# Three hops of an attention-weighted graph layer: other lags and another order of the engines' operations, sums announced in halves, a ring of eight products

## What was changed

The operations of a step are put into functions of their own, which take a lag, and each engine calls them in another order. In the first hop the product is now at lag 2, attention at lag 4, the weighted sum at lag 8, the updates at lags 8 and 9; in the later hops they are at 0, 2, 5 and 6, and 6 and 7. `rt`, `mask` and `low` get eight places in place of four; `rt` and `mask` now lie in the space of `agg`, which is free during a hop. The weighted sum of a group is announced in two halves of two tiles, one for each bank, and VectorE updates each half on its own, with its own load of two column numbers. VectorE's types and mask are made one behind the other under one wait. The loop's arithmetic is the same.

```diff
-                rt = tensor(ctx, f"rt{hop}", [P, UNROLL, GROUP, WIDE])
+                rt = spare[:, 0:rt_words].rearrange("p (u t w) -> p u t w", u=RING, t=GROUP)
+                mask = spare[:, rt_words:rt_words + mask_words].bitcast(BF16).rearrange("p (u t q) -> p u t q", u=RING, t=GROUP)
...
+                def update(s, lag, half):
+                    if s.live(lag):
+                        e, g2 = s.e, s.slot(lag, 2)
+                        q = load_sections(s, mybir.EngineType.DVE, at_wide, (z.sections - 1) * WIDE, lag, 2 * half, 2)
+                        s.wait_ge((s_acc, lambda i: 2 * (i - lag) + half + 1), (s_fade, done(lag)))
+                        for t in (2 * half, 2 * half + 1):
+                            s.wait_ge((s_taken, lambda i: GROUP * (i - lag) + t))
+                            to = acc[:, bass.ds(q[t % 2], WIDE)]
+                            e.scalar_tensor_tensor(to, to, fade[:, g2, t:t + 1], bank[b_acc + half][:, t % 2 * WIDE:t % 2 * WIDE + WIDE],
+                                                   ALU.mult, ALU.add).then_inc(s_taken.h, 1)
...
                 def vector_hop(s):
...
+                    if first:
+                        product(s, 2)
+                        update(s, 9, 1)
+                        running(s, 6)
+                        types(s, 0)
+                        least(s, 5)
+                        update(s, 8, 0)
+                        falling(s, 6)
+                    else:
+                        running(s, 4)
+                        product(s, 0)
+                        update(s, 7, 1)
+                        falling(s, 4)
+                        update(s, 6, 0)
+                        least(s, 3)
...
+                def weigh(s, lag, half):
+                    if s.live(lag):
+                        s.wait_ge((s_ets, done(lag)), (s_taken, lambda i: GROUP * (i - lag) - 2 + 2 * half))
+                        for t in (2 * half, 2 * half + 1):
+                            mm = s.e.matmul(bank[b_acc + half][:, t % 2 * WIDE:t % 2 * WIDE + WIDE], weight_t[:, s.slot(lag, 2), t, :],
+                                            rt[:, s.slot(lag, RING), t, :], start=True, stop=True)
+                        mm.then_inc(s_acc.h, 1)
 
                 def tensor_hop(s):
...
+                    if first:
+                        turn_weights(s, 7)
+                        weigh(s, 8, 0)
+                        turn_products(s, 2)
+                        keys(s, 3)
+                        weigh(s, 8, 1)
+                        relate(s, 0)
+                        attend(s, 4)
+                    else:
+                        turn_products(s, 0)
+                        weigh(s, 6, 1)
+                        turn_weights(s, 4)
+                        weigh(s, 5, 0)
+                        keys(s, 1)
+                        attend(s, 2)
...
                 def scalar_hop(s):
...
+                    scalar_idx(s, others, idx, s_rt, 2)
+                    if first:
+                        tanh(s, 3)
+                        copy_relations(s, 1)
+                        fading(s, 7)
+                        copy_weights(s, 6)
+                        exponents(s, 5)
+                        copy_products(s, 1)
+                    else:
+                        copy_relations(s, 0)
+                        exponents(s, 4)
+                        copy_products(s, 1)
+                        fading(s, 5)
+                        copy_weights(s, 5)
+                        tanh(s, 2)
```

More of the change, by code:

```diff
@@ L652, in first_idx, with scalar_idx, load_sections @@
                 e.activation(idx[:, b, :], others[:, b * BATCH * GROUP:(b + 1) * BATCH * GROUP], ACT.Copy).then_inc(s_copy_idx.h, 1)
[L654 to L658, removed]
+        def scalar_idx(s, others, idx, s_free, lag=0):
+            if s.i > lag and s.live(lag) and (s.i - lag) % BATCH == 0:
+                s.wait_ge((s_free, done(lag + 1)))
+                s.e.activation(idx[:, ((s.i - lag) // BATCH - 1) % (RING // BATCH), :],
+                               others[:, bass.ds(s.at(lambda i: GROUP * (i - lag + RING - BATCH)), BATCH * GROUP)], ACT.Copy)\
                     .then_inc(s_copy_idx.h, 1)
-        def load_sections(s, e_type, at_section, most, lag):
+        def load_sections(s, e_type, at_section, most, lag, first=0, count=GROUP):
             _, values = nc.values_load_multi_w_load_instructions(
-                at_section[0:1, bass.ds(s.at(lambda i: GROUP * (i - lag)), GROUP)], engines=[e_type],
+                at_section[0:1, bass.ds(s.at(lambda i: GROUP * (i - lag) + first), count)], engines=[e_type],
                 min_val=0, max_val=most, skip_runtime_bounds_check_because="a count of sections")
@@ L1736, in gnn_two_layers @@
                 tile_low = tensor(ctx, f"tile_low{hop}", [P, 2, GROUP])
-                low = tensor(ctx, f"low{hop}", [P, UNROLL, GROUP + 1])
+                low = tensor(ctx, f"low{hop}", [P, RING, GROUP + 1])
                 fall = tensor(ctx, f"fall{hop}", [P, 2, GROUP])
@@ L1745, in gnn_two_layers @@
                 square = qt[:, :].rearrange("p (t d) -> p t d", d=z.D)
+                windows = 16 * GROUP if first else 16 * (GROUP + 1)
                 def sync_hop(s):
@@ L1756, in sync_hop @@
                         else:
[L1757 to L1760, removed]
+                            of = kept(rel_kept, s, 0)
+                            s.wait_ge((s_rt, done(UNROLL)), apart=True)
@@ new lines, in sync_hop @@
+                            s.e.dma_start(rel[:, g4, :], of).then_inc(s_row[g4].h, 16)
+                    if s.live(2):
+                        g4, g8 = s.slot(2, UNROLL), s.slot(2, RING)
+                        q = load_sections(s, mybir.EngineType.SP, at_column, (z.sections - 1) * P, 2)
+                        if not first:
+                            of = kept(mask_kept, s, 2)
+                            s.wait_ge((s_min, done(2 + UNROLL, GROUP)), apart=True)
+                            s.e.dma_start(mask[:, g8, :, :].rearrange("p t q -> p (t q)"), of).then_inc(s_win[g4].h, 16)
+                        s.wait_ge((s_att, done(2 + UNROLL)))
@@ L1761, in sync_hop @@
                         for t in range(GROUP):
                             s.e.dma_start(window[:, g4, t, :], qt[:, bass.ds(q[t], P)]).then_inc(s_win[g4].h, 16)
[L1763 to L1767, removed]
@@ L1769, in vector_hop @@
-                def vector_hop(s):
[L1770 to L1828, removed]
@@ L1867, in scalar_hop @@
-                def scalar_hop(s):
-                    e = s.e
-                    if s.live(4):
-                        s.wait_ge((s_et, done(4)), (s_acc, done(6)))
-                        e.activation(weight_t[:, s.slot(4, 2), :, :].rearrange("p t d -> p (t d)"), bank[b_et][:, :], ACT.Copy).then_inc(s_ets.h, 1)
-                    if s.live(2):
-                        s.wait_ge((s_kw, done(2)), (s_att, done(4)))
-                        e.activation(right[:, s.slot(2, 2), :], bank[b_kw][:, :], ACT.Tanh).then_inc(s_th.h, 1)
-                    scalar_idx(s, others, idx, s_rt)
-                    if s.live(1):
-                        s.wait_ge((s_rtt, done(1)), (s_kw, done(3)))
-                        e.activation(rtt[:, s.slot(1, 2), :], bank[b_rtt][:, :], ACT.Copy).then_inc(s_rts.h, 1)
-                    if not first and s.live(0):
-                        g2, g4 = s.slot(0, 2), s.slot(0, UNROLL)
-                        s.wait_ge((s_row[g4], ring_count(0, UNROLL, 32)), (s_rt, done(2)))
-                        e.activation(bank[b_rel + g2][:, :], rel[:, g4, :], ACT.Copy).then_inc(s_copied.h, 1)
-                    if first and s.live(1):
-                        g2, g4 = s.slot(1, 2), s.slot(1, UNROLL)
-                        s.wait_ge((s_rt, done(1)), (s_keep[g4], ring_count(1 + UNROLL, UNROLL, 32)))
-                        e.activation(rel[:, g4, :], bank[b_rel + g2][:, :], ACT.Copy).then_inc(s_copied.h, 1)
-                    if s.live(3):
-                        g2, g4 = s.slot(3, 2), s.slot(3, UNROLL)
-                        s.wait_ge((s_low, done(3)), (s_et, done(5)))
-                        for t in range(GROUP):
-                            e.activation(weight[:, g2, t, :], att[:, g2, t, :], ACT.Exp, scale=-1.0, bias=low[:, g4, t + 1:t + 2]).then_inc(s_exp.h, 1)
-                        s.wait_ge((s_fall, done(3)), (s_taken, done(5, GROUP)))
-                        e.activation(fade[:, g2, :], fall[:, g2, :], ACT.Exp).then_inc(s_fade.h, 1)
@@ new lines, in sync_hop @@
+                    if first and s.live(5):
+                        g4, g8 = s.slot(5, UNROLL), s.slot(5, RING)
+                        rel_to, mask_to = kept(rel_kept, s, 5), kept(mask_kept, s, 5)
+                        s.wait_ge((s_copied, done(5)), (s_oht, done(5)))
+                        s.e.dma_start(rel_to, rel[:, g4, :]).then_inc(s_keep[g4].h, 16)
```

(127 more changed lines are left out.)

46 lines of the change are left out of this document (10 added, 36 removed).

## The computation

```python
rel = edge_emb[edge_type]
agg = entity_emb
for _ in range(3):                      # the hops
    h, t = agg[head], agg[tail]
    left = h @ q_w
    right = tanh(rel * t @ k_w)
    att = sum(left * right, axis=1)
    e = exp(att - segment_max(att, head)[head])
    w = e / segment_sum(e, head)[head]
    summed = segment_sum(w[:, None] * rel * t, head)
    agg = summed / maximum(segment_sum(1, head), 1)[:, None]
    agg = agg / maximum(norm(agg), 1e-12)
    out = out + agg + entity_emb
```

## Baseline

| what | value |
|---|---|
| device time, median of 3 | 9269.54 us (9264.42 to 9278.97) |
| profiled execution, its time and its span | 9289.94 us and 9288.0 us |
| busy: TensorE, VectorE, ScalarE, GpSimd | 7197.4, 6265.0, 6206.8, 6399.8 us |
| gathers of the hops: count, busy, mean of one | 4992, 4712.5 us, 944 ns |
| granted TensorE clock, whole program | 0.909 |

### Profiler output for the unedited kernel

How to read it: one execution, slowest core, us unless ns; L and a number is a source line. 1 busy time by engine, 2 the same in 40 slices (tenths; PEclk the granted TensorE clock), 3 DMA queues, 4 the chain that set the end, 5 groups by cost and what they waited for, 6 DMA issues and landing times. The chain is left out here.

```text
span 9288.0 us, 246972 instructions
## 1 busy us (share of the span) xinstructions
PE 7197.4 (77%) x47197; PEld 5416.1 (58%) x47197; DVE 6265.0 (67%) x27819; ACT 6206.8 (67%) x15860; POOL 6399.8 (69%) x6756
## 2 busy tenths in 40 slices
PE   3677677777699999999997777777776877777775
PEld 2555555555466666666665555665664655566564
DVE  5788888886666666666666666666665666666666
ACT  0588888887466666555565777777775777777774
POOL 4777777776366666666665777777775777777774
PEclk8677877876799999999998999999998999999998
DMA  3222222223377777777776666666666666666665
GB/s 78 53 54 53 53 54 53 54 54 55 90 206 204 205 207 204 198 201 202 201 203 159 184 184 184 184 184 184 184 184 136 188 185 184 184 183 185 183 185 118
DMA packets 1390850, 1403.18 MB, mean 151 GB/s; under 512 B 239511, under 2 KB 1066680, under 8 KB 1390136
## 3 DMA queue, kind: packets, MB, share of 16 engines
q1 hardware_dynamic: 1173398, 951.42, 33.7%
q0 software_dynamic: 216064, 444.28, 21.9%
q10 hardware_dynamic: 876, 2.56, 0.1%
HBM read 888.87 MB, written 183.76 MB: 115 GB/s over the span
## 5 line engine op out<-in xcount | busy, mean ns | idle before, releaser
L622 POOL DMA_INDIRECT tails<-node_rows,idx x4992 | 4712.5, 944 | 2024.0 <-issue 1537.3
L1778 DVE SCALAR_TENSOR_TENSOR acc<-acc,fade,banks 128x129 f32 x4992 | 1724.3, 345 | 1258.4 <-PE banks L1863 864.8
L1863 PE MATMUL banks<-rt,weight_t 128*128 128x129 f32 x9984 | 1429.4, 286 | 755.3 <-DVE acc L1778 722.0
L622 POOL DMA_INDIRECT l_rows<-in_x_dram,l_idx x1664 | 1596.2, 959 | 531.8 <-issue 473.0
L1863 PEld LDWEIGHTS banks<-rt,weight_t 128*128 128x128 f32 x9984 | 1231.0, 193 | 993.4 <-issue 981.9
L1871 ACT ACTIVATE weight_t<-banks 128x512 f32<-128x512 f32 x1248 | 745.5, 597 | 1517.6 <-PE banks L1850 1387.4
L1891 ACT ACTIVATE weight<-att,low 128x128 f32<-128x128 f32 x4992 | 1591.1, 396 | 17.5 <-DVE low L1814 12.3
L1796 DVE TENSOR_TENSOR rt<-banks,tails 128x512 f32<-128x512 f32 x1248 | 862.3, 691 | 942.3 <-DMA tails<-node_rows,idx 690.1
L1843 PE MATMUL banks<-right,window 128*128 128x128 f32 x9984 | 1406.3, 285 | 0.3 <-DVE tile_low L1784 0.2
L1784 DVE CUSTOM_DVE_ANT_0 att<-banks,mask 128x128 f32<-128x128 f32 x4992 | 1240.3, 286 | 129.4 <-PE banks L1843 124.9
L1854 PE MATMUL banks<-rtt,k_sb 128*128 128x512 f32 x2496 | 1309.6, 607 | 1.4 <-ACT rtt L1878 1.4
(11 more groups left out here) (314 smaller groups left out, 9357.6 us busy)
## 6 DMA issues: line engine op xcount, KB each, us to landing
window<-qt SPq DMA_DIRECT2D x4992, 64.0 KB
rel<-rel_kept SPq DMA_DIRECT2D x832, 256.0 KB
rows_in<-tile_rows SPq DMA_DIRECT2D x416, 256.0 KB
rel_kept<-rel SPq DMA_DIRECT2D x416, 256.0 KB
mask<-mask_kept SPq DMA_DIRECT2D x832, 128.0 KB
tails<-node_rows,idx POOLq DMA_INDIRECT x4992
mask_kept<-mask SPq DMA_DIRECT2D x416, 128.0 KB
l_rows<-in_x_dram,l_idx POOLq DMA_INDIRECT x1664
```

Source lines behind the costliest of these rows:

```text
L622: e.indirect_dma_start(out=rows[:, g, t, :], out_offset=None, in_=of, in_offset=bass.IndirectOffsetOnAxis(ap=idx[:, b, first + t:first + t ...
L1778: e.scalar_tensor_tensor(to, to, fade[:, g2, t:t + 1], bank[b_acc + t // 2][:, t % 2 * WIDE:t % 2 * WIDE + WIDE], ALU.mult, ALU.add).then_ ...
L1863: mm = e.matmul(bank[b_acc + t // 2][:, t % 2 * WIDE:t % 2 * WIDE + WIDE], weight_t[:, s.slot(4, 2), t, :], rt[:, s.slot(4, UNROLL), t, :] ...
```

## A guess before measuring

The prediction took GpSimd's gathers to bound the later two hops, and TensorE near its own pace plus waiting the first: 9270 - 170 (less waiting) + 10 (drain) = 9110 us, with a range of 8970 to 9235.

## Measured

Run time went up by 4.3%.

The kernel after took 9669.15 us (median of 8 runs, 9659.59 to 9672.56), beside 9270.91 us before. The ratio is 1.0426, with a 95% interval of 1.0415 to 1.0438: 398 us slower. The forecast was 9110 us, faster.

What follows compares the result with a forecast made beforehand.

Steps and rivals of the forecast that it cites:

- The later two hops are bound by GpSimd and can only keep their time.: Second and third hop: GpSimd sets the pace; four gathers, 4.99 us a step, stay, so no gain there.
- The pause comes once in a turn of the first hop, and another order doesn't remove it.: First hop, every eight steps: TensorE waits 2.2 us for VectorE's product, VectorE up to 6.1 us for issue; this stays.
- 330 us with it hidden: First hop: gain if the pause were hidden as well, ending near 8950 us.
- doesn't hide it: First hop: the buffers of two places don't hide VectorE's pause from TensorE.
- TensorE's own pace in the first hop is 4.9 us a step, what lies between that and 5.81 is waiting, and this falls by 0.4 us a step, 170 us.: First hop, 416 steps: about half of 0.81 us of waiting a step goes, 0.4 us each, 170 us.
- 10 us of longer drain.: Longer pipelines cost a few more steps to drain, and VectorE loads column numbers twice a step: 10 us added.
- The way to the other side: VectorE's second load: first hop gains nothing, later hops lose 0.1 us on each of 832 steps, 9360 us; slower 0.09.

## Afterwards

### Why the prediction was wrong

The prediction was 9110 us, faster; the measured time is 9669.15 us.

**The main cause.** VectorE now stands still for 4.1 us in every turn of eight steps of the second hop, and at the new order's pace nothing makes this time up. The change made VectorE's loop body in the later hops longer, from 306 to 338 instructions, and at its new place the second hop's loop is fetched anew in every turn: the queue that carries instructions moves five packets a turn, where it moved none before. At the same time the new order gave VectorE a step of its own of 5.12 us, over the 4.99 us that GpSimd needs for the four gathers of a step. The second hop's gathers span 2349 us in place of 2077, 272 of the 398 us. That the pause costs this much here is shown: with VectorE's loop moved by 90 instructions (and that of the third hop by 128, which changed nothing there) the kernel took 9463.5 us, 206 us less. That it costs nothing where VectorE has slack is shown too: with the same pause put into the second hop of the old kernel, that one took 9284.46 us beside 9276.01, no difference. Behind the pause its steps take about 4.4 us. That the second load of column numbers takes the slack away is shown without a pause, where removing it gave back the whole 49 us of each later hop; with the pause it gave back 116 of the 272 us.

By my sum a turn of eight steps takes the larger of two times: the gathers' 8 x 4.99 = 39.9 us, or eight of VectorE's own steps and the pause. For the new order that is 8 x 5.12 + 4.1 = 45.1 us, and 45.4 was measured. For the old one with the pause it is at most 8 x 4.4 + 4.1 = 39.3 us, under the gathers, and 40.0 was measured.

Point by point:

- *The later two hops are bound by GpSimd and can only keep their time.* This is the step that failed. It held for the old order. It took the pace of the busiest engine for a floor that nothing else was near, and never summed VectorE's own step with the new register loads in it (5.12 us, over 4.99). The later hops lost 272 and 49 us.
- *The pause comes once in a turn of the first hop, and another order doesn't remove it.* Right as far as it went: 4.1 us before, 4.3 us after. But the prediction took it for a property of that hop and not of the place and length of VectorE's code, although a hop with a pause and two without stood in the same trace. So it could not see that 32 more instructions may bring the pause to another hop. Its price was sized too low as well: 160 us (330 us with it hidden less 170 without), where moving it away gives 204 us in the old kernel (9071.89 against 9276.01 us). Nor did "doesn't hide it" go far enough: TensorE's wait for the product in a turn rose from 2.2 to 4.1 us.
- *TensorE's own pace in the first hop is 4.9 us a step, what lies between that and 5.81 is waiting, and this falls by 0.4 us a step, 170 us.* This failed too. With the pauses in place the gathers of the first hop spanned 36 us more than before, and with them away in both orders the new one is better by 18 us, 0.04 us a step. With the pause moved away a step of the old order took 5.28 us (2197.5 / 416) in place of 5.81, so the pause and the clock that fell with it made 0.5 us of the difference. Most of the rest is TensorE's own work and not waiting: without pauses it was busy 989 of 1000 us in the old order and 986 in the new one, at the full clock and 5.2 us a step. The 4.9 us came from counting matmuls in a stretch of 5 us and was too low.
- *10 us of longer drain.* Outside the gathers it was 29 us.
- *The way to the other side: VectorE's second load of column numbers lengthens its step, the later hops lose 0.1 us a step, 9360 us.* The mechanism was there and its size without a pause nearly right: 0.12 us a step in the third hop. The first hop did gain nothing. With one load of four numbers in place of two, and no pauses, the kernel took 9080.85 us and the later hops 2077.5 us each, against 9179.79 us with two loads. What it missed was the pause of the second hop, and it got too small a chance.

**What stays open.** With one load of four numbers in place of two loads the new order's step is 4.88 us, and with the pause in the second hop the kernel took 9496.66 us. Of the 272 us, 156 stay. Why the step is not about 4.4 us, as in the old order, wasn't tried by itself. One candidate is the load: it takes 0.97 us here and 0.34 us in the old order, and without these 0.63 us the step would be 4.25 us by my estimate. Another is the order: the old one set the updates between the minima, under which their register work hides, while the new one puts two updates and their register work side by side. Further, that the pause comes when the loop body reaches a fourth piece of about 128 instructions is a rule inferred from the traces and my count of the instructions. The places were chosen by it, and it agrees with all 18 hop loops of the six kernels run here, five with the pause and thirteen without; how the engine keeps and replaces its pieces was not measured.

### What to carry to other kernels

Where a loop is fetched anew can be read in one look: a line for the instruction queue in the middle of a steady loop, and an engine that waits for "issue" once a turn, several microseconds at a time. Look for it before any work on the order inside the loop, and after each change count the instructions of the loop's body and see where it stands; moving it can be worth more than the change (204 us in the old kernel). And before a change adds register work to an engine that is not the bottleneck, sum that engine's own step: its distance from the bottleneck is what swallowed the pause in the old kernel.

### What the runs showed of the hardware that I had not expected

- The same 338 instructions of VectorE cost a pause of 4.1 us a turn at one place of the code and none at another; 90 instructions further on it was gone, and the kernel fell from 9669.15 to 9463.5 us. The instruction queue moved five packets of 8 KB a turn in the one case and none in the other.
- TensorE's granted clock fell with the pause: 0.94 in the second hop of the new kernel with it and 1.00 without it, 0.96 and 1.00 in that of the old one, and 0.95 and 1.00 in the old one's first hop.
- A load of column numbers into registers of VectorE took 0.34 us for four numbers in the old order, 0.53 us for two and 0.97 us for four in the new one. The 0.34 us stand in the new kernel as well, in its first part, which the change doesn't touch. VectorE's work beside the load isn't the reason: one load of two runs beside a product of 0.69 us and the other behind a small subtraction, and both take 0.53 us or little more. The fast loads begin at a multiple of four numbers and take four; the slow ones take two, or begin two further on. Whether that makes the difference wasn't tried. The Trainium skill (Runtime: NRT & Kernel Launch, Instruction fetch mechanics) says of register loads, which it describes as loads from HBM, that each register costs about 200 ns. These read from SBUF. The 0.97 us of four and the 0.53 us of two come near it (0.24 and 0.27 us each), the 0.34 us don't.
